# One PSUM accumulator for layer two and two PSUM copies of the rotated fields, with products, low halves and layer one reordered

## The diff under test

Layer two's accumulator becomes one set of banks, and its 16 activations that sum it (`sum2`) come before the negation on ScalarE. The free banks hold a second rotated tile, so both are copied at the start of a phase. Products 4 and 5 change places in the split: GpSimd makes the low halves of 3 and 4 one after the other, VectorE those of 1, 5 and 7. VectorE does products 4 to 7 in a row. TensorE does the last product of the chunk before, then all of layer one, then the negated sum, then products 2, 1, 3, 6, 4, 0, 5.

```diff
-SPLIT = (1, 4, 7)
-POOLED = (3, 5)
+SPLIT = (1, 5, 7)
+POOLED = (3, 4)
-PE_ORDER = (2, 1, 3, 4, 0, 6, 5, 7)
+PE_ORDER = (2, 1, 3, 6, 4, 0, 5, 7)
-SLOT2 = (0, 1, 4, 5, 2, 3, 5, 4)
+SLOT2 = (0, 1, 4, 5, 2, 3, 4, 5)
...
-        rot_ps = ctx.enter_context(nc.psum_tensor("rot_ps", [P, 2, HALF], F32))
-        ps2 = [ctx.enter_context(nc.psum_tensor(f"ps2_{s}", [P, 2, HALF], F32)) for s in range(2)]
+        ps2 = ctx.enter_context(nc.psum_tensor("ps2", [P, 2, HALF], F32))
+        rot_ps = [ctx.enter_context(nc.psum_tensor(f"rot_ps{t}", [P, 2, HALF], F32)) for t in range(2)]
...
                 low(i, 0, 3)
-                gathers(0, 2, 3)
                 pool.wait_ge(row_ready, 2 * i + 6)
-                low(i, 0, 5)
-                gathers(0, 3, 4)
+                low(i, 0, 4)
+                gathers(0, 2, 4)
                 gathers(1, 0, 1)
...
-                gathers(1, 1, 3)
+                gathers(1, 1, 4)
                 add_products(i, 1)
                 low(i, 1, 3)
-                gathers(1, 3, 4)
-                low(i, 1, 5)
+                low(i, 1, 4)
                 store_group(i + 2)
...
-                products2(i, k, 0, last)
-                products2(i, k, 1, last)
-                products2(i, k, 2, last)
                 if not last:
                     products1(i, k + 1, 1)
-                products2(i, k, 3, last)
+                for p in range(4):
+                    products2(i, k, p, last)
                 low(i, k, 1)
-                products2(i, k, 4, last)
-                products2(i, k, 5, last)
-                low(i, k, 4)
-                products2(i, k, 6, last)
-                products2(i, k, 7, last)
+                for p in range(4, 8):
+                    products2(i, k, p, last)
+                low(i, k, 5)
...
                 copy_rot(i, k, 2)
+                copy_rot(i, k, 3)
+                if exists(i, k, 1):
+                    sum2(i, k - 1)
                 minus(i, k)
                 high(i, k, 1)
-                if exists(i, k, 1):
-                    sum2(i, k - 1)
                 high(i, k, 3)
                 if not last:
                     relu1(i, k + 1)
+                    sum1_begin(i, k + 1)
                 high(i, k, 4)
                 high(i, k, 5)
-                copy_rot(i, k, 3)
                 if not last:
-                    sum1_begin(i, k + 1)
                     sum1_end(i, k + 1)
                 high(i, k, 7)
...
-                if exists(i, k, 2):
-                    pe.wait_ge(sum2_done, 2 * i + k - 1)
+                if exists(i, k, 1):
+                    pe.wait_ge(sum2_done, 2 * i + k)
                 pe.wait_ge(minus_ready, 2 * i + k + 1)
...
+                if exists(i, k, 1):
+                    pair2(i, k - 1, PE_ORDER[-1])
                 if not last:
                     pair1(i, k + 1, 0)
-                if exists(i, k, 1):
-                    pair2(i, k - 1, PE_ORDER[-1])
+                    pair1(i, k + 1, 1)
+                    apart16(i, k + 1)
                 pair2_minus(i, k)
-                if not last:
-                    apart16(i, k + 1)
-                pair2(i, k, PE_ORDER[0])
-                if not last:
-                    pair1(i, k + 1, 1, end=True)
-                for p in PE_ORDER[1:-1]:
+                for p in PE_ORDER[:-1]:
                     pair2(i, k, p)
```

More of the change, by code:

```diff
@@ L137, in build @@
         ps1 = ctx.enter_context(nc.psum_tensor("ps1", [P, 2, HALF], F32))
-        rot_ps = ctx.enter_context(nc.psum_tensor("rot_ps", [P, 2, HALF], F32))
-        ps2 = [ctx.enter_context(nc.psum_tensor(f"ps2_{s}", [P, 2, HALF], F32)) for s in range(2)]
-        top_banks = [ps1[:, 0, :], ps1[:, 1, :], rot_ps[:, 0, :], rot_ps[:, 1, :]]
+        ps2 = ctx.enter_context(nc.psum_tensor("ps2", [P, 2, HALF], F32))
+        rot_ps = [ctx.enter_context(nc.psum_tensor(f"rot_ps{t}", [P, 2, HALF], F32)) for t in range(2)]
+        top_banks = [ps1[:, 0, :], ps1[:, 1, :], rot_ps[0][:, 0, :], rot_ps[0][:, 1, :]]
         ids_here = sem("ids_here")
@@ L253, in phase @@
                 load_apart(i, k + 2)
-                sp.wait_ge(copy_ready, 2 * (2 * i + k) + 1)
-                sp.wait_ge(z2_ready, done + 3)
+                sp.wait_ge(copy_ready, 2 * (2 * i + k) + 2)
                 load_rot(i, k + 2, 2)
-                load_rot(i, k + 2, 0)
+                load_rot(i, k + 2, 3)
                 sp.wait_ge(z1_ready, PAIRS1 * (2 * i + k + 2))
                 load_fields(i, k + 2)
+                sp.wait_ge(z2_ready, done + 3)
+                load_rot(i, k + 2, 0)
                 sp.wait_ge(z2_ready, done + 4)
@@ L263, in phase @@
                     spread_x1(i, k + 1, order)
-                sp.wait_ge(copy_ready, 2 * (2 * i + k) + 2)
-                load_rot(i, k + 2, 3)
             for order in range(2):
@@ L442, in products1 @@
                     if j == 0:
-                        dve.wait_ge(low_ready, NS * (2 * i + k - 2) + SPLIT.index(4) + 1)
+                        dve.wait_ge(pool_low_ready, NP * (2 * i + k - 2) + POOLED.index(4) + 1)
                     else:
-                        dve.wait_ge(pool_low_ready, NP * (2 * i + k - 2) + POOLED.index(5) + 1)
+                        dve.wait_ge(low_ready, NS * (2 * i + k - 2) + SPLIT.index(5) + 1)
                 elif exists(i, k, 1):
-                    dve.wait_ge(mm1_done, 2 * j + 1)
+                    dve.wait_ge(mm1_done, j + 1)
                 dve.tensor_tensor(z[:, SLOT1[j], :, :], src.unsqueeze(1).to_broadcast([P, 2, N]),
@@ L465, in tile_free @@
                         dve.wait_ge(summed_here, 16 * (2 * i + k))
-                elif p in (1, 2):
+                elif p == 1:
                     if exists(i, k, 1):
-                        dve.wait_ge(low_ready, NS * (2 * i + k - 1) + SPLIT.index((1, 7)[p - 1]) + 1)
+                        dve.wait_ge(low_ready, NS * (2 * i + k - 1) + SPLIT.index(1) + 1)
+                elif p == 2:
+                    if exists(i, k, 1):
+                        dve.wait_ge(mm2_done, done - PAIRS2 + PE_DONE[6])
                 elif p == 3:
                     if exists(i, k, 1):
-                        dve.wait_ge(mm2_done, done - PAIRS2 + PE_DONE[6])
+                        dve.wait_ge(low_ready, NS * (2 * i + k - 1) + SPLIT.index(7) + 1)
                 elif p == 4:
                     if last:
-                        dve.wait_ge(low_ready, NS * (2 * i + k - 1) + SPLIT.index(4) + 1)
+                        dve.wait_ge(pool_low_ready, NP * (2 * i + k - 1) + POOLED.index(4) + 1)
                     else:
@@ L478, in tile_free @@
                     if last:
-                        dve.wait_ge(pool_low_ready, NP * (2 * i + k - 1) + POOLED.index(5) + 1)
+                        dve.wait_ge(low_ready, NS * (2 * i + k - 1) + SPLIT.index(5) + 1)
                     else:
-                        dve.wait_ge(mm1_done, 3 * (2 * i + k + 2))
+                        dve.wait_ge(mm1_done, 3 * (2 * i + k + 1) + 2)
                 elif p == 6:
+                    dve.wait_ge(mm2_done, done + PE_DONE[2])
+                else:
                     dve.wait_ge(pool_low_ready, NP * (2 * i + k) + POOLED.index(3) + 1)
-                else:
-                    dve.wait_ge(mm2_done, done + PE_DONE[2])
             def products2(i, k, p, last=False):
@@ L494, in products2 @@
                     dve.wait_ge(copy_ready, 2 * (2 * i + k) + TILE[p] - 1)
-                    factor = rot_ps[:].rearrange("p a n -> p (a n)")
+                    factor = rot_ps[TILE[p] - 2][:].rearrange("p a n -> p (a n)")
                 dve.tensor_tensor(z[:, SLOT2[p], :, :], x1_arr[:, k, 2 * ARR[p]:2 * ARR[p] + 2, :],
@@ L541, in high16 @@
                 if exists(i, k, 1):
-                    act.wait_ge(mm1_done, 3 if isinstance(i, int) and 2 * i + k == 1 else 3 * (2 * i + k - 1) + 2)
+                    act.wait_ge(mm1_done, 3 * (2 * i + k))
                     act.activation(z5_parts[64:128, :], z5, ACT.Copy, scale=-1.0).then_inc(z5_minus_ready, 1)
@@ L569, in sum1_begin @@
                     act.wait_ge(kept1, 2 * i + k)
-                relu_sums(ps1, b1_sb, sums1, slice(0, P), 0, EX // 2)
+                relu_sums(ps1, b1_sb, sums1, slice(0, P), 0, EX // 4)
             def sum1_end(i, k):
-                relu_sums(ps1, b1_sb, sums1, slice(0, P), EX // 2, EX).then_inc(sum1_done, 1)
+                relu_sums(ps1, b1_sb, sums1, slice(0, P), EX // 4, EX).then_inc(sum1_done, 1)
                 act.wait_ge(sum1_done, 2 * i + k + 1)
@@ L581, in sum2 @@
                 rows = slice(0, P)
-                relu_sums(ps2[k % 2], b2_sb, sums2, rows).then_inc(sum2_done, 1)
+                relu_sums(ps2, b2_sb, sums2, rows).then_inc(sum2_done, 1)
                 act.wait_ge(sum2_done, 2 * i + k + 1)
@@ L603, in copy_rot @@
                 act.wait_ge(rot_here[k][1], 32 * (i + 1))
-                if t == 3 or exists(i, k, 1):
```

(32 more changed lines are left out.)

## The computation

```python
e = jnp.stack([tbl_0[ids[:, 0]], ..., tbl_31[ids[:, 31]]], axis=1)      # (1024, 32, 64)
def _cin_layer(h, h0, W, b):
    Wr = W.reshape(W.shape[0], Hn, Mn)
    x = jnp.einsum('bhd,bmd,ohm->bod', h, h0, Wr) + b[None, :, None]
    return jax.nn.relu(x)
x1 = _cin_layer(e, e, W1, b1)                                          # 128 outputs
direct2 = _cin_layer(x1[:, :64], e, W2, b2)                            # 128 outputs
z = jnp.sum(jnp.concatenate([x1[:, 64:], direct2], axis=1), axis=-1)
h = jnp.concatenate([z, dense_ctx], axis=1)
h = jnp.maximum(h @ W_top1 + b_top1, 0.0)
h = jnp.maximum(h @ W_top2 + b_top2, 0.0)
y = h @ W_top3
```

## Baseline

| what | value |
|---|---|
| time, median of 3 runs | 2119.76 us (2117.84 to 2121.41) |
| profiled execution, time and span | 2122.57 us, 2120.9 us |
| busy share of the span: PE, DVE, ACT, POOL | 97%, 94%, 79%, 72% |
| granted TensorE clock, mean | 0.997 of full speed (2.4 GHz) |
| layer two product on DVE, rotated tile in PSUM / in SBUF (L496) | 2282 ns / 2284 ns, 128 each |
| layer one product on DVE (L448) | 2658 ns, 126 |
| low half on POOL (L338) / on DVE (L457) | 4607 ns, 128 / 2311 ns, 192 |
| negated sum on ACT (L599) / high half on ACT (L592) | 1918 ns, 64 / 1912 ns, 320 |
| idle of TensorE before z_high matmuls (L688), ended mostly by POOL's z_low | 31.5 us |
| chain that ended last: PE, POOL, issue | 63%, 16%, 15% |
| adding DMA into zs, issue to landing | 11.6 us, 64 of 1024 KB |

### Profiler output for the unedited kernel

One profiled execution on the slowest core, in us unless ns is written; L12 is line 12 of the kernel. 1 busy time (PEld: TensorE's weight loads), 2 busy tenths in 40 slices (PEclk: granted clock), 3 DMA queues, 4 the chain that ended last, 5 costly groups with the idle time before them and its releaser, 6 DMA issues.

```text
span 2120.9 us, 27203 instructions
## 1 busy us (share of the span) xinstructions
PE 2052.1 (97%) x6876; PEld 1292.6 (61%) x6876; DVE 1984.4 (94%) x915; ACT 1685.1 (79%) x4942; POOL 1517.5 (72%) x832
## 2 busy tenths in 40 slices
PE   4999999999999999999999999999999999999998
PEld 2566666666666666666666666666666666666654
DVE  3999999999999999999999999999999999999991
ACT  2788888878878878878878878878888888888873
POOL 5678778778777778777778778778777777776430
PEclk9999999999999999999999999999999999999999
DMA  7778878778877777877877877877877877877840
GB/s 215 217 190 219 220 190 216 219 190 215 224 193 211 218 191 212 228 192 207 223 193 206 231 193 204 226 193 202 232 194 201 232 191 199 238 196 194 227 106 0
DMA packets 124049, 426.66 MB, mean 201 GB/s; under 512 B 25554, under 2 KB 25938, under 8 KB 115715
## 3 DMA queue, kind: packets, MB, share of 16 engines
q1 hardware_dynamic: 92562, 322.24, 48.3%
q0 software_dynamic: 31472, 104.25, 26.6%
HBM read 195.97 MB, written 12.60 MB: 98 GB/s over the span
## 4 chain that ended last, share of the span: by engine, by line
PE 63%; POOL 16%; issue 15%; ACT 2%; DVE 2%; DMA 2%; SPq 0%; POOLq 0%; DVEq 0%; ACTq 0%
PE ps L688 51%; POOL z_low L338 13%; PE ps L666 10%; POOL zs L330 1%; POOL gates L318 1%; DVE z L496 1%; ACT ps L560 1%; ACT z_high L592 1%; DMA rot<-field_rows 1%; PE ps L777 1%; DVE z L448 0%; DMA x_arr<-x 0%; POOL gathered L303 0%; DVE z_low L457 0%; SPq L225 0%
## 5 line engine op out<-in xcount | busy, mean ns | idle before, releaser
L338 POOL TENSOR_TENSOR z_low<-z,z_high 128x2048 fp32r<-128x2048 f32 x128 | 589.7, 4607 | 264.3 <-ACT z_high L592 241.0
L303 POOL DMA_INDIRECT gathered<-in_table,row_no x256 | 595.9, 2328 | 60.3 <-issue 53.9
L592 ACT ACTIVATE z_high<-z 128x2048 fp32r<-128x2048 f32 x320 | 606.8, 1912 | 38.2 <-DVE z L496 38.1
L560 ACT ACTIVATE ps<-ps,b_sb 128x64 f32<-128x64 f32 x2048 | 598.6, 321 | 10.0 <-PE ps L688 9.9
L496 DVE TENSOR_TENSOR z<-x_arr,rot_ps 128x2048 f32<-128x2048 f32 x256 | 573.6, 2282 | 23.1 <-ACT rot_ps L606 23.1
L496 DVE TENSOR_TENSOR z<-x_arr,rot 128x2048 f32<-128x2048 f32 x256 | 574.3, 2284 | 7.7 <-DMA x_arr<-x 7.7
L688 PE MATMUL ps<-z_high,w_high 128*128 128x512 f32 x1280 | 487.1, 461 | 31.5 <-POOL z_low L338 30.7
L560 ACT ACTIVATION_READ_ACCUMULATOR ps<-ps,b_sb 128x1 f32 x2048 | 496.1, 242 | 0.0
L457 DVE TENSOR_TENSOR z_low<-z,z_high 128x2048 fp32r<-128x2048 f32 x192 | 443.7, 2311 | 32.8 <-ACT z_high L592 30.9
L666 PE MATMUL ps<-z,w_sb 128*128 128x512 f32 x1024 | 461.9, 594 | 6.3 <-ACT ps L560 4.4
L688 PE MATMUL ps<-z,w_sb 128*128 128x512 f32 x1024 | 461.4, 593 | 0.7 <-DVE z L496 0.7
(11 more groups left out here) (53 smaller groups left out, 1182.6 us busy)
## 6 DMA issues: line engine op xcount, KB each, us to landing
rot<-field_rows SPq DMA_DIRECT2D x256, 512.0 KB, 6.2
x_arr<-x SPq DMA_DIRECT2D x128, 512.0 KB, 6.1
x_arr<-x SPq DMA_DIRECT2D x256, 256.0 KB, 7.0
zs<-z POOLq DMA_DIRECT2D x64, 1024.0 KB, 11.6
fields<-field_rows SPq DMA_DIRECT2D x63, 512.0 KB, 10.3
leftover<-field_rows SPq DMA_DIRECT2D x64, 256.0 KB, 3.9
z_parts<-leftover POOLq DMA_DIRECT2D x63, 256.0 KB, 3.8
field_rows<-gathered POOLq DMA_DIRECT2D x62, 128.0 KB, 2.5
```

Of the source, the lines that this page charges most:

```text
L303: pool.indirect_dma_start(gathered[:, j * D:(j + 1) * D], None, table, bass.IndirectOffsetOnAxis(ap=row_no[:, part, n:n + 1], axis=0)).the ...
L338: pool.tensor_tensor(z2_low[:, LOW_SLOT[p], :, :], z[:, SLOT2[p], :, :], z2_high[:, HIGH_SLOT[p], :, :].bitcast(F32), op=ALU.subtract).the ...
L560: last = act.activation(ps[rows, half, at:at + D], ps[rows, half, at:at + D], ACT.Relu, bias=bias[rows, :], accum_out=sums[rows, e:e + 1])
L592: act.activation(z2_high[:, HIGH_SLOT[p], :, :], z[:, SLOT2[p], :, :], ACT.Copy).then_inc(high_ready, 1)
```

## On the chip

Slower: a run takes 1.0% more time than it did.

The kernel takes 2140.95 us after the change (median, 2140.19 to 2143.16) and took 2119.16 us before it on the same chip: 21.8 us slower, ratio 1.0103, 95% interval 1.0086 to 1.0121. The profiled execution took 2140.56 us, its span is 2138.7 us.

The account below looks back on a forecast made before the run. The prediction took TensorE to bound each phase, with GpSimd's chain to product 3 deciding its gap; 0.3 us for the gap and 0.1 to 0.2 for the accumulator, in all 0.45 times 63 phases, gave 2148 us, range 2112 to 2180.

Parts of the forecast that it names:

- TensorE sets the phase, and relief for VectorE pays only through TensorE's gap: Phase of 16 batch rows: TensorE sets its 31.78 us; relieving VectorE pays at best by letting TensorE's 0.66 us gap close.
- The size of the relief: On VectorE, layer one products and the four PSUM products beside GpSimd's low halves: some 0.4 to 0.8 us a phase saved.
- The gap grows from 0.66 to about 1.0 us: On TensorE before split product 3, waiting for GpSimd's low half: about 1.0 us instead of 0.66, 0.3 us more a phase.
- The 7.2 us predicted for GpSimd's chain: Negated sum's matmuls to product 3: gate and adding DMA 2.40 us, start 0.15, low half 4.61, against 6.2 of TensorE work.
- The single accumulator, whose sums and negation have to fit beside layer one, costs 0.1 to 0.2 us a phase: Before the negated sum: 16 sums (4.8 us) and negation (1.9) against layer one's 7.3 us, perhaps 0.1 to 0.2 more.
- The adding DMA may land later: The adding DMA now starts with the spreading of x1 and may land later; no size given.
- 28 us in all, 2148 us: Whole kernel: 0.45 us a phase times 63 phases, 28 us slower, giving 2148 us; slower was given 0.70.

## Afterwards

### Why the prediction was right

**The main cause.** The change puts all of layer one ahead of the negated sum (the first matmuls of SUMMED) on TensorE, and so takes work from between the negated sum and split product 3. GpSimd's way between the two has to fit beside what is left: a small DMA (the gate), the issue of the adding DMA and the low half of product 3, 7.07 us in the trace. TensorE has 6.24 us of matmuls for it and idles 0.83 us in the phase looked at; before it idled about 0.66 there, for another reason (ScalarE's high half came late). The recorded idle of TensorE on this wait, 14.1 us in 32 waits before and 20.8 us in 31 after, puts the difference at 0.23 us a phase in the mean. When GpSimd made the low half of product 3 for half of its columns only, the gap vanished and the kernel took 2099.2 us instead of 2141 (less than before the change, but with a part of the work left out).

**The second cause.** With one accumulator ScalarE has to read the sums and make the negated high half within the time of layer one on TensorE, which is just too short. With half of layer two's sums left out the phase fell from 32.07 to 31.96 us, 0.11 us, and the time to 2130.7 us, with the gap before product 3 unchanged. 0.23 and 0.11 make the 0.34 us by which a phase has grown (31.73 to 32.07); everything else on TensorE takes as long before as after. 63 phases make some 21 us of it. Start and end of the kernel, which the sum of the prediction doesn't count, shift this by a few us: the profiled executions lie 18.0 us apart, the medians 21.8.

The steps of the prediction:

- *TensorE sets the phase, and relief for VectorE pays only through TensorE's gap.* Right. A layer one product fell from 2658 to 2281 ns, VectorE was 17 us less busy, and the kernel became 21.8 us slower. Only with the gap before product 3 taken out does a chain through VectorE's low halves come to limit, at 31.38 us a phase. The size of the relief was wrong: 0.4 to 0.8 us a phase predicted, 17 us or 0.27 a phase measured, since VectorE's own low half of product 5 moved beside a GpSimd low half. As VectorE wasn't on the path, the time doesn't show it.
- *The gap grows from 0.66 to about 1.0 us.* Right in kind, too large in size: it is 0.83 in the phase looked at, and 0.61 before and 0.82 after in the mean of 60 phases. The 7.2 us predicted for GpSimd's chain counted 0.15 us between the adding DMA's issue and the low half. The operation queues up behind the issue without that delay: 1020.76 + 0.99 for the issue and 4.61 for the low half are 1026.36, and product 3 starts at 1026.46. The low half's record of 5.02 us begins at 1021.39, 0.36 us before the issue's record ends, so it isn't a slower low half: where GpSimd had waited before a low half, beside VectorE's products with a factor in PSUM, the record is 4.61 us.
- *The single accumulator, whose sums and negation have to fit beside layer one, costs 0.1 to 0.2 us a phase.* Right, 0.11. Not foreseen: in the last phase, with no layer one left, TensorE waits 7.08 us for them, once.
- *The adding DMA may land later.* Wrong: it landed after 7.5 us instead of 11.6. It was left out of the sum, so the time doesn't show it. With the low half of product 3 put ahead of the DMA, which was then issued 5.7 us later in the phase, its landing did become the limit, and the kernel took 2269.7 us.
- *28 us in all, 2148 us.* 21.8 us and 2140.95; the term that was too large is the gap's growth, 0.3 us a phase predicted and 0.23 measured in the mean, beside 0.15 and 0.11 for the sums. The phase grew by 0.34 us where 0.45 were predicted.

The change's own gain is real and can be named. Layer one's products on VectorE no longer stand beside GpSimd's low halves; the four products that do, with one factor in PSUM, take 2280 ns, no more than alone. The Trainium skill, SBUF — State Buffer, section Who interferes with whom, has it that VectorE's instructions with two SBUF inputs contend with GpSimd's that read SBUF, and that those with at most one do not, outside its two-port modes. The traces agree: before the change a layer one product (both factors in SBUF) that began at 995.13 beside a GpSimd low half took 2.99 us and one at 1008.22 with none beside it 2.28, while the products with a factor in PSUM take 2282 and 2280 ns before and after. The cost came back as order: what was freed on VectorE wasn't on the path, and what was moved on TensorE was.

### What to carry to other kernels

A block of work that is moved on the limiting engine also takes away cover: list for each helper engine the chain between the matmul that starts it and the matmul that needs it, and compare it with what the limiting engine still does in between. When two buffers become one, the reader of the buffer joins that list, and the work that now has to stand in front of it can't cover anything else. Relief for an engine is worth nothing until the limiting chain is shortened: here VectorE's came to count only when 0.7 us a phase had been taken from GpSimd's.

### What the runs showed of the hardware

Of a GpSimd low half and a VectorE low half (two SBUF inputs each) that overlap, the one that begins second loses the time. In the kernel with the low half of product 3 ahead of the adding DMA, GpSimd's began second, overlapped VectorE's for 0.53 us and took 5.00 us instead of 4.61, nearly the overlap. VectorE's low half of product 5 began second beside GpSimd's of product 4 and took 2.90 us with 0.74 us of overlap in the changed kernel, 3.54 with 1.38 when half of the sums were left out, 3.94 with 1.79 with GpSimd's low half ahead of the DMA, and 4.85 with 2.70 with layer one's pair moved back (means over the phases), against 2.29 alone. In each of the four it ends some 2.15 us after GpSimd's does, nearly its whole time.

The adding DMA of 1024 KB landed after 11.6 us (median) before the change, 7.5 after it, 9.2 when half of the sums were left out and 10.4 when issued later. The loads beside it don't move in step with it or against it: the 256 KB copies of x1 landed after 7.0, 7.8, 9.4 and 5.2 us, the 512 KB loads of the rotated tiles after 6.2, 3.9, 3.8 and 4.1. The Trainium skill, Trainium Kernel Development and Optimization, Key Constraints, says that DMAs from the SyncE, ScalarE and GpSimd queues run on the same 16 DMA engines and interleave. Whether that is the reason here no run shows.

TensorE's clock fell after an idle stretch. In the kernel with layer one's second pair and leftover moved back, the windows around the 3.78 us wait read (window in us, its length, then busy us of PE, PEld, DVE, ACT and POOL, granted clock, DMA share, GB/s):

```profile
1011.00:1015.00 4.00, 0.47 (x2) 0.00 (x0) 4.00 (x3) 3.88 (x16) 3.26 (x2) 1.00 0.57 180
...
1016.20:1018.70 2.50, 2.50 (x7) 1.97 (x6) 1.67 (x1) 2.50 (x2) 0.00 (x0) 0.51 0.77 249
1018.70:1022.00 3.30, 3.30 (x9) 1.53 (x9) 2.82 (x2) 0.01 (x1) 2.42 (x3) 1.00 0.31 84
```

The granted clock was 0.51 behind the wait, the lower level of 1.2 GHz, and 1.00 again from 1018.7. The four groups of the negated sum lasted 3.50 us (1015.25 to 1018.75) against 1.94 in the changed kernel (1017.45 to 1019.39), so the wait cost another 1.6 us there. The gap of 0.83 us left the clock at 1.00 (the window from 1022 to 1030 of the changed kernel).
